# Turning x1 behind the second batch's scores in a fused attention and expert kernel, with the last residual on VectorE

## The chip, the cores and the metric

The kernel runs on one core of a Trainium2 chip. The metric is the device time of one execution in microseconds. The engines are TensorE (PE; its weight loads are listed as PEld), VectorE (DVE), ScalarE (ACT), GpSimd (POOL) and SyncE (SP, which issues most DMAs). Each works through its own instructions in order and waits for the others by semaphores.

## The reference

There are 16 batches of 128 tokens with 256 features, and a context of the same shape. Two layers are computed:

```
q = layernorm(x);  k = v = ctx
ig, fg = concat(q, k, v) @ igate_kernel + igate_bias, ... @ fgate_kernel + fgate_bias      # 8 heads
per head (32 features), mLSTM:
  log_D = (cumsum of log_sigmoid(fg), differences, lower triangle) + ig.T
  D = exp(log_D - rowmax);  C = (q @ k.T / sqrt(32)) * D
  h = C / (max(|C.sum(-1)|, exp(-rowmax)) + 1e-6) @ v
h = h * rsqrt(mean(h^2 over the head) + 1e-6)
x1 = x + h

t = layernorm(x1);  route = argmax(softmax(t @ switch_w + switch_b));  8 experts
out = x1 + prob_max * (gelu(t @ w1[e] + b1[e]) @ w2[e] + b2[e])      # e is the token's expert
```

## The kernel before

**Stages.** Up to about 38 us the kernel norms x, turns q and the context into columns, and computes the gates. Then comes the attention loop (to about 151 us), a tail that ends with the last router logits (about 165 us), a routing calculation on VectorE (to about 182 us), and then 23 tiles of 128 tokens, sorted by expert, through the two expert products (to the end). The change touches the loop and the tail.

**The loop.** The batches are handled in pairs, and `attention(i)` for i = 0 to 7 (`PAIRS` = 8) is written once for each engine. The loops are unrolled, and the order of the calls in each engine's `attention` is the order of its queue. Batch 2i has q = 0 and batch 2i+1 has q = 1. In one iteration:

- TensorE: `scores(i, 0)` writes exponents (L900, L902) and scores (L910) of batch 2i; `route(i-3)` multiplies the normed columns of an earlier pair by the router's weights (L936); `sums(i)` adds up squares (L891); `turn_x1(i-2)` transposes x1 of pair i-2 in four transposes (L948), after a wait for `x1_ready`; `values(i-1, 1)` multiplies by v for the second batch of the pair before (L927); then `scores(i, 1)` and `values(i, 0)`.
- ScalarE: `decays` turns exponents into decays (L724, two per batch). `squares(i+1, j)` sums the squares of half of the next expert's weights (L700). `hi(i, h)` writes half of expert i's weights, scaled, in f16 (L732). `x1_cols(i-2)` copies the turned x1 out of PSUM (L739). `square_heads` (L745), `rms` (L751, L754) and `rstd` (L672, L674) belong to the norms.
- VectorE: `products` (L1180) multiplies scores by decays; `scale(i)` reads the logits (L1239) and makes the f16 scale of the next weights (L1257 to L1263); `after_heads(i-1)` gives `divide` (L1200 to L1208, it writes `heads`) and `sum_squares` (L1216); `stats_x1(i-2)` takes the statistics of x1 (L1227, L1231); `lo(i, h)` writes the f16 remainder of the weights (L1249).
- GpSimd: `spread_queries` for the two batches of the next pair (L586, four copies a batch), and then `residual(i-1)`, which multiplies `heads` by the rms (L567) and adds it to x (L574), so that x1 of pair i-1 is ready.
- SyncE: loads of the exponents' parts, of v and of expert weights (1 MB each half), stores of x1, and for batches 12 to 15 loads of the columns that were put aside in DRAM (`late_load`, into `late_cols`). The weight load of the last expert waits until batch 11 has been scored.

These waits hold the pieces together: `rms(i-1)` is followed by `residual(i-1)` on GpSimd, `turn_x1(i-1)` on TensorE and `x1_cols(i-1)` on ScalarE. `divide(j)` of VectorE waits for `heads_done` (values of both batches), and, before it writes `heads`, for x1 of pair j-1. `squares(e, 0)` waits for `sums(e-1)`, and `sums(e)` for `squares(e, 1)`. The bank that holds the turned x1 is free once `x1_cols` has copied it; the copy's target is free once the route before has read it.

**The tail.** After the loop TensorE does the last values product, then route(5), turn_x1(6), route(6), turn_x1(7), route(7). Between them `idle(n, bank)` issues n products of 128x512 whose results nothing reads. ScalarE and VectorE follow with the statistics, the copy, the rms and the logits of the last two pairs. `scales()` on VectorE makes ten small arrays for the expert stage. The residual of pair 7 is done by GpSimd.

Of the kernel before, what the change touches and what calls it, by code (L numbers as in the profile page):

```python
# [21 lines left out]
ALU = mybir.AluOpType  # L22
# [8 lines left out]
P = 128  # L31
NH = 8
HD = 32
# [8 lines left out]
def xattn_ffn_kernel(nc, x, ctx_in, ig_w, ig_b, fg_w, fg_b, sw_w, sw_b, w1, b1, w2, b2, out):  # L42
# [28 lines left out]
    with ExitStack() as stack:  # L71
# [279 lines left out]
        def has(n, low, high):  # L351

            return not isinstance(n, int) or low <= n < high
# [174 lines left out]
        def _(pool):  # L528
# [34 lines left out]
            def residual(j):  # L563

                by_head = heads.rearrange("p q (h d) -> p (q h) d", h=NH)
                pool.wait_ge(rms_ready, j + 1)
                nc.gpsimd.tensor_tensor(  # L567
                    by_head, by_head,
                    head_rms[:].rearrange("p q h -> p (q h)").unsqueeze(2).broadcast_to([P, 2 * NH, HD]),
                    ALU.mult).then_inc(heads_normed, 1)  # L570
                pool.wait_ge(heads_normed, j + 1)
                pool.sem_inc(waited[1], 1)
                two = rows[:, at(2 * j, 2), 0:D]
                nc.gpsimd.tensor_tensor(two, two, heads, ALU.add).then_inc(x1_ready, 1)  # L574
# [19 lines left out]
            for i in range(PAIRS):  # L594
# [3 lines left out]
                if i >= 1:  # L598
                    residual(i - 1)
                    pool.wait_ge(x1_ready, i)  # L600
            residual(PAIRS - 1)


            pool.wait_ge(heads_done, B)
# [50 lines left out]
        def _(act):  # L655
# [100 lines left out]
            def attention(i):  # L756
                decays(2 * i, 0)
                if isinstance(i, int) and i == 0:
                    hi(0, 1)
                if has(i, 2, PAIRS):  # L760
                    x1_cols(i - 2)
                if has(i, 0, E - 1):
                    squares(i + 1, 0)
                if has(i, 1, PAIRS):
                    hi(i, 0)
                decays(2 * i + 1, 1)
                if has(i, 1, PAIRS):
                    square_heads(i - 1)
                    hi(i, 1)
                if has(i, 0, E - 1):  # L770
                    squares(i + 1, 1)
                if has(i, 1, PAIRS):
                    rms(i - 1)
                if has(i, 2, PAIRS):
                    rstd(i - 2 + PAIRS)
# [39 lines left out]
        def _(pe):  # L815
# [136 lines left out]
            def attention(i):  # L952
                scores(i, 0)
                if has(i, 1, PAIRS):
                    pe.wait_ge(logits_read, i)
                if has(i, 3, PAIRS):
                    route(i - 3)
                if has(i, 1, PAIRS):
                    sums(i).then_inc(logits_done, 1)
                if has(i, 2, PAIRS):  # L960
                    turn_x1(i - 2)
                if has(i, 1, PAIRS):
                    values(i - 1, 1)
                scores(i, 1)
                values(i, 0)

            sums(0).then_inc(logits_done, 1)
# [5 lines left out]
            pe.wait_ge(decay_ready, KC * B)  # L973
            idle(6, 0)
            values(PAIRS - 1, 1)
            for j, n, m in ((PAIRS - 3, 0, 0), (PAIRS - 2, 2, 5), (PAIRS - 1, 2, 0)):
                idle(n, 0)
                pe.wait_ge(logits_read, j + 3)
                route(j).then_inc(logits_done, 1)
                if j + 1 < PAIRS:  # L980
                    idle(m, 0)
                    turn_x1(j + 1)
# [90 lines left out]
        def _(dve):  # L1073
# [169 lines left out]
            def late_logits(j):  # L1243
                dve.wait_ge(logits_done, j + 4)
                take_logits(j).then_inc(logits_read, 1)
# [54 lines left out]
                attention(i)  # L1300


            divide, sum_squares = after_heads(PAIRS - 1)
            late_logits(PAIRS - 3)
            stats_x1(PAIRS - 2)
            divide()
            sum_squares()
            late_logits(PAIRS - 2)
            scales()
            stats_x1(PAIRS - 1)  # L1310
            late_logits(PAIRS - 1)


# [178 lines left out]
```

## Time and profile before

| | |
|---|---|
| median of 3 runs | 338.12 us (337.96 to 339.83) |
| the profiled execution | 336.01 us |
| its span in the trace | 334.2 us |
| mean granted clock of TensorE | 0.948 of full |
| busy: PE, DVE, ACT, POOL | 88%, 74%, 54%, 41% of the span |
| idle of ScalarE ahead of L739 | 21.7 us in 7 waits |
| idle of VectorE ahead of L1200 | 19.1 us in 7 waits |
| the attention loop's last L1249 starts at | 149.31 us |
| the last router logits (L1239) start at | 165.23 us |

The span runs from the first to the last instruction in the trace; the execution's own time has some 1.8 us around it. Times in the trace count from the span's start. "Idle before" of a row is how long the engine had nothing running ahead of that row, and behind the arrow stands the instruction that ended the wait.

### The profile page before, as it was taken

The page shows a single profiled execution, that of the slowest core. Times are in us where ns is not written, and L with a number is a line of the kernel's source. Part 1 is how long each engine was busy: PE and PEld are TensorE (multiplying, and loading weights), DVE is VectorE, ACT ScalarE, POOL GpSimd, SP SyncE. Part 2 cuts the span into 40 slices and gives each one's busy share as a digit, 9 for nine tenths or more (in the row PEclk, how much of TensorE's full clock was granted, in tenths as well). Part 3 has the DMA queues.
Part 4 walks back from the last instruction along what each step waited for, and adds up shares of the span by engine and source line. Part 5 has one row for each costly group of instructions (what it writes and reads, how often), then busy time and mean ns, then how long its engine had stood idle before and what let it go on. Part 6 is the DMA issues. An engine that isn't in the chain of part 4 may idle for free.

```text
span 334.2 us, 8109 instructions
## 1 busy us (share of the span) xinstructions
PE 295.1 (88%) x2408; PEld 207.0 (62%) x2408; DVE 247.4 (74%) x631; ACT 180.9 (54%) x353; POOL 135.5 (41%) x155
## 2 busy tenths in 40 slices
PE   7898889697978879795897889999999999999990
PEld 3896445374555645564443577777777778777760
DVE  4674564958869678596787578898998989888761
ACT  5555686795979779462200155554445554545530
POOL 7300061638455551504405713455453545323243
PEclk9999997979999995998597899999999999999997
DMA  6899487527371192111250420323122231311100
GB/s 157 281 345 380 113 280 252 192 96 267 77 274 36 49 293 62 43 50 63 82 201 3 153 95 23 59 38 49 40 38 52 33 46 32 47 19 22 22 9 0
DMA packets 30708, 36.56 MB, mean 109 GB/s; under 512 B 6016, under 2 KB 26688, under 8 KB 30544
## 3 DMA queue, kind: packets, MB, share of 16 engines
q1 hardware_dynamic: 23824, 29.82, 26.9%
q0 software_dynamic: 4416, 5.15, 9.5%
q10 hardware_dynamic: 2432, 1.11, 1.1%
q8 instruction: 23, 0.38, 0.4%
q14 instruction: 13, 0.11, 0.1%
HBM read 28.50 MB, written 8.47 MB: 111 GB/s over the span
## 4 chain that ended last, share of the span: by engine, by line
PE 56%; DVE 12%; ACT 8%; POOL 6%; DMA 6%; issue 6%; POOLq 1%; DVEq 0%; SPq 0%; ACTq 0%
PE psum L1020 19%; PE psum L1039 18%; PE psum L927 4%; PE psum L848 4%; POOL shared L567 3%; PE psum L910 3%; ACT shared L700 3%; ACT weights L732 2%; POOL rows L574 2%; DMA shared<-decay_dram 2%; DMA shared<-late_dram 2%; PE psum L948 2%; PE psum L1007 1%; DVE shared L1367 1%; PE psum L902 1%
## 5 line engine op out<-in xcount | busy, mean ns | idle before, releaser
L803 ACT ACTIVATE shared<-psum,b_cols,gelu_scale 128x128 f32<-128x128 f32 x184 | 69.1, 456 | 85.1 <-PE psum L1020 85.1
L1020 PE MATMUL psum<-shared,weights 128*128 128x128 f16 x1104 | 93.2, 222 | 2.6 <-DVE shared L1412 2.6
L1020 PEld LDWEIGHTS psum<-shared,weights 128*128 x1104 | 78.4, 99 | 26.2 <-issue 4.3
L1039 PE MATMUL psum<-weights,shared 128*128 x368 | 87.7, 327 | 1.0
L641 POOL DMA_INDIRECT out_dram<-shared,scatter_now x23 | 41.6, 1807 | 63.7 <-DVE shared L1442 63.0
L586 POOL COPY shared<-weights 32x256 f32<-32x256 f32 x48 | 26.9, 560 | 56.9 <-PE psum L910 53.9
L1249 DVE SCALAR_TENSOR_TENSOR weights<-weights,weight_scale 128x2048 f16<-128x2048 f32 x16 | 37.6, 2347 | 2.4 <-ACT weights L732 2.4
L927 PEld LDWEIGHTS psum<-shared 128*128 128x128 f32 x256 | 32.6, 203 | 5.1 <-issue 4.4
L1422 DVE SCALAR_TENSOR_TENSOR shared<-shared,hidden_scale 128x512 f16<-128x512 f32 x46 | 34.6, 751 | 1.6
L927 PE MATMUL psum<-shared 128*128 128x96 f32 x256 | 33.1, 286 | 0.3 <-DVE shared L1180 0.3
L732 ACT ACTIVATE weights<-weights,weight_scale 128x2048 f16<-128x2048 f32 x16 | 31.9, 1996 | 2.4 <-DVE weight_scale L1263 2.4
L700 ACT ACTIVATE shared<-weights 128x2048 f16<-128x2048 f32 x16 | 30.5, 1905 | 3.1 <-PE psum L891 3.1
L1039 PEld LDWEIGHTS psum<-weights,shared 128*128 128x128 f16 x368 | 26.7, 98 | 7.1 <-issue 2.4
L819 PE MATMUL psum<-mask,identb 128*128 128x512 bf16 x116 | 30.6, 417 | 0.0
L628 POOL DMA_INDIRECT shared<-x_dram,gather_now x19 | 20.3, 1071 | 17.3 <-DVE shared L1405 10.0
L1419 DVE TENSOR_SCALAR shared<-shared,hidden_scale 128x512 f16<-128x512 f32 x46 | 22.4, 488 | 5.9 <-ACT shared L803 5.0
L1180 DVE SCALAR_TENSOR_TENSOR shared<-psum,shared 128x512 f32<-128x512 f32 x32 | 20.8, 684 | 7.3 <-PE psum L910 4.7
L910 PE MATMUL psum<-shared,weights 128*128 128x512 f32 x48 | 25.5, 656 | 0.0
L567 POOL TENSOR_TENSOR shared<-shared,head_rms 128x512 f32<-128x512 f32 x8 | 12.9, 1610 | 23.5 <-ACT head_rms L754 23.4
L948 PE MATMUL psum<-ident,rows 128*128 128x128 f32 x32 | 5.7, 305 | 17.7 <-POOL rows L574 17.7
L819 PEld LDWEIGHTS psum<-mask,identb 128*128 128x128 bf16 x116 | 12.4, 109 | 13.4 <-issue 3.8
L724 ACT ACTIVATE shared<-psum 128x512 f32<-128x512 f32 x32 | 17.5, 587 | 1.7 <-PE psum L902 1.6
(190 smaller groups left out, 387.8 us busy)
## 6 DMA issues: line engine op xcount, KB each, us to landing
weights<-in_L_ffn_w_dram SPq DMA_DIRECT2D x16, 1024.0 KB, 7.7
x_dram<-rows SPq DMA_DIRECT2D x8, 258.0 KB, 2.7
rows<-in_x_dram SPq DMA_DIRECT2D x8, 256.0 KB, 6.1
shared<-in_ctx_dram SPq DMA_DIRECT2D x8, 256.0 KB, 5.5
shared<-in_ctx_dram SPq DMA_DIRECT2D x16, 128.0 KB, 2.0
out_dram<-rows SPq DMA_DIRECT2D x1, 2048.0 KB, 8.0
late_dram<-weights ACTq DMA_DIRECT2D x4, 256.0 KB, 6.0
shared<-late_dram SPq DMA_DIRECT2D x4, 256.0 KB, 7.7
```

The source lines that it names most:

```text
L586: nc.gpsimd.tensor_copy(q_diag[own, b % 2, :].rearrange("p (k c) -> p k c", k=KC)[:, :, P * g:P * (g + 1)], columns_at(b)[own, 0:D].rearra ...
L641: pool.indirect_dma_start(out=out_f, out_offset=bass.IndirectOffsetOnAxis(ap=scatter_now[:, u:u + 1], axis=0), in_=y_tile[:, u % 2, :], in ...
L700: nc.scalar.activation(junk, raw(e)[:, HALF * j:HALF * (j + 1)], ACT.Square, accum_out=partial_sums[:, j:j + 1]).then_inc(sq_done, 1)
L732: nc.scalar.activation(part(e, W1HI + HALF * h, HALF), raw(e)[:, HALF * h:HALF * (h + 1)], ACT.Copy, scale=scale_of(e, h)).then_inc(hi_rea ...
L803: ins = nc.scalar.activation(hidden[:, q, P * c:P * (c + 1)], hidden_ps[q][c // 4][:, P * (c % 4):P * (c % 4 + 1)], ACT.Gelu_apprx_tanh, b ...
L819: nc.tensor.matmul(psum[:, bank, :], stationary, moving, start=True, stop=True)
L910: nc.tensor.matmul(score_ps[k], columns_at(b)[:, D + P * k:D + P * (k + 1)], q_diag[:, b % 2, G * P * k:G * P * (k + 1)], start=True, stop ...
L927: last = nc.tensor.matmul(target, decay[:, q, P * h:P * (h + 1)], moving, start=True, stop=True)
L1020: last = nc.tensor.matmul(hidden_ps[q][c // 4][:, P * (c % 4):P * (c % 4 + 1)], part(e, w_at + F * k + P * c, P), tok_cols[:, q, P * (KC * ...
L1039: last = nc.tensor.matmul(out_, hid16[:, q, FC * P * j + P * c:FC * P * j + P * (c + 1)], w, start=(c == 0 and j == 0), stop=(c == FC - 1 ...
L1249: nc.vector.scalar_tensor_tensor(part(e, W1LO + HALF * h, HALF), raw(e)[:, HALF * h:HALF * (h + 1)], scale_of(e, h), part(e, W1HI + HALF * ...
L1422: nc.vector.scalar_tensor_tensor(hid16[:, q, FC * P + a:FC * P + b], hidden[:, q, a:b], hidden_scale[:, ds(e, 1)], hid16[:, q, a:b], ALU.m ...
```

## The change

It makes three edits, all in the order of work:

1. In `attention(i)`, TensorE's `turn_x1(i-2)` moves from before `values(i-1, 1)` to behind `scores(i, 1)`; ScalarE's `x1_cols(i-2)` moves from behind the first `decays` to behind `hi(i, 1)`.
2. The residual of the last pair moves from GpSimd to VectorE. There it stands behind `late_logits(6)`, and `stats_x1(7)` now follows it at once, ahead of `scales()`.
3. In the tail, 16 and not 5 unread products stand between route(6) and turn_x1(7).

```diff
@@ GpSimd
                 if i >= 1:
                     residual(i - 1)
                     pool.wait_ge(x1_ready, i)
-            residual(PAIRS - 1)
@@ ScalarE, attention(i)
                 decays(2 * i, 0)
                 if isinstance(i, int) and i == 0:
                     hi(0, 1)
-                if has(i, 2, PAIRS):
-                    x1_cols(i - 2)
                 if has(i, 0, E - 1):
                     squares(i + 1, 0)
...
                 if has(i, 1, PAIRS):
                     square_heads(i - 1)
                     hi(i, 1)
+                if has(i, 2, PAIRS):
+                    x1_cols(i - 2)
                 if has(i, 0, E - 1):
                     squares(i + 1, 1)
@@ TensorE, attention(i)
                 if has(i, 1, PAIRS):
                     sums(i).then_inc(logits_done, 1)
-                if has(i, 2, PAIRS):
-                    turn_x1(i - 2)
                 if has(i, 1, PAIRS):
                     values(i - 1, 1)
                 scores(i, 1)
+                if has(i, 2, PAIRS):
+                    turn_x1(i - 2)
                 values(i, 0)
@@ TensorE, tail
-            for j, n, m in ((PAIRS - 3, 0, 0), (PAIRS - 2, 2, 5), (PAIRS - 1, 2, 0)):
+            for j, n, m in ((PAIRS - 3, 0, 0), (PAIRS - 2, 2, 16), (PAIRS - 1, 2, 0)):
@@ VectorE
+            def residual(j):
+                by_head = heads.rearrange("p q (h d) -> p (q h) d", h=NH)
+                dve.wait_ge(rms_ready, j + 1)
+                nc.vector.tensor_tensor(
+                    by_head, by_head,
+                    head_rms[:].rearrange("p q h -> p (q h)").unsqueeze(2).broadcast_to([P, 2 * NH, HD]),
+                    ALU.mult).then_inc(heads_normed, 1)
+                dve.wait_ge(heads_normed, j + 1)
+                two = rows[:, 2 * j:2 * j + 2, 0:D]
+                nc.vector.tensor_tensor(two, two, heads, ALU.add).then_inc(x1_ready, 1)
+
             divide, sum_squares = after_heads(PAIRS - 1)
             late_logits(PAIRS - 3)
             stats_x1(PAIRS - 2)
             divide()
             sum_squares()
             late_logits(PAIRS - 2)
+            residual(PAIRS - 1)
+            stats_x1(PAIRS - 1)
             scales()
-            stats_x1(PAIRS - 1)
             late_logits(PAIRS - 1)
```

## Rows read from the trace of the kernel before

**Rows 1.** Waits between 66 and 151 us: who waited for whom, total, times, longest.

```profile
ACT shared L739 <- PE psum L948: 18.0, 6, 4.9
DVE head_norm L1200 <- PE psum L927: 18.2, 6, 4.1
```

**Rows 2.** Timeline of ScalarE: start, duration, line, shapes, idle before it.

```profile
85.15 1.99 ACT L732 ACTIVATE weights<-weights,weight_scale 128x2048 f16<-128x2048 f32 x1
...
92.30 0.30 ACT L751 ACTIVATE head_rms<-head_rms,eps_col 128x16 f32<-128x16 f32 x1
...
93.19 1.06 ACT L724 ACTIVATE shared<-psum 128x512 f32<-128x512 f32 x2
96.59 0.60 ACT L739 ACTIVATE shared<-psum 128x512 f32<-128x512 f32 x1 [2.34 <-PE psum L948]
```

**Rows 3.** Timeline of TensorE in the loop.

```profile
82.07 0.66 PE L948 MATMUL psum<-ident,rows 128*128 128x128 f32 x4 [2.41 <-POOL rows L574]
82.56 1.92 PE L927 MATMUL psum<-shared 128*128 128x96 f32 x16
84.32 0.38 PE L900 MATMUL psum<-mask,identb 128*128 128x512 bf16 x1
...
85.59 1.98 PE L910 MATMUL psum<-shared,weights 128*128 128x512 f32 x4
...
95.90 0.66 PE L948 MATMUL psum<-ident,rows 128*128 128x128 f32 x4 [2.47 <-POOL rows L574]
...
128.48 3.75 PE L910 MATMUL psum<-shared 128*128 128x512 f32 x4
```

**Rows 4.** Timeline of VectorE in the loop.

```profile
93.80 1.29 DVE L1180 SCALAR_TENSOR_TENSOR shared<-psum,shared 128x512 f32<-128x512 f32 x2 [0.22 <-ACT shared L724]
...
95.52 0.35 DVE L1263 TENSOR_SCALAR weight_scale<-exponent 128x2 int32<-128x2 int32 x1
98.35 0.24 DVE L1200 SCALAR_TENSOR_TENSOR head_norm<-psum,exp_negmax 128x8 f32<-128x8 f32 x2 [2.48 <-PE psum L927]
```

**Rows 5.** Two lines of VectorE over the span: shortest, median and longest; and the mean.

```profile
L1263 DVE TENSOR_SCALAR weight_scale<-exponent x8: 169/343/918, 38.0 to 138.6; 128x2 int32<-128x2 int32 x8
...
L1249 DVE SCALAR_TENSOR_TENSOR weights<-weights,weight_scale 128x2048 f16<-128x2048 f32 x16 | 37.6, 2347 | 2.4 <-ACT weights L732 2.4
```

**Rows 6.** Timeline of GpSimd in the same iteration.

```profile
87.73 3.41 POOL L586 COPY shared<-weights 32x256 f32<-32x256 f32 x4 [3.91 <-PE psum L910]
93.00 1.48 POOL L567 TENSOR_TENSOR shared<-shared,head_rms 128x512 f32<-128x512 f32 x1 [1.86 <-ACT head_rms L754]
94.66 1.18 POOL L574 TENSOR_TENSOR rows<-rows,shared 128x512 f32<-128x512 f32 x1 [0.18 <-POOL shared L567]
```

**Rows 7.** DMA issues at 117.49 and 120.10 us: KB, us to landing.

```profile
weights<-in_L_ffn_w_dram SPq DMA_DIRECT2D x1, 1024.0 KB, 4.9
...
shared<-late_dram SPq DMA_DIRECT2D x1, 256.0 KB, 7.1
```

**Rows 8.** Timeline of ScalarE and GpSimd beside those loads.

```profile
124.73 1.90 ACT L700 ACTIVATE shared<-weights 128x2048 f16<-128x2048 f32 x1
...
127.34 1.74 POOL L586 COPY shared<-shared 32x256 f32<-32x256 f32 x4 [3.85 <-issue]
```

**Rows 9.** Windows view, 124 to 140 us: busy by engine, granted clock, DMA share, GB/s.

```profile
124.00:140.00 16.00, 14.08 (x60) 8.12 (x58) 10.99 (x24) 11.49 (x16) 6.04 (x10) 0.79 0.28 85
```

**Rows 10.** Timeline of TensorE in the tail.

```profile
147.13 1.46 PE L819 MATMUL psum<-mask,identb 128*128 128x512 bf16 x6
...
158.04 2.34 PE L819 MATMUL psum<-mask,identb 128*128 128x512 bf16 x5
161.30 1.12 PE L948 MATMUL psum<-ident,rows 128*128 128x128 f32 x4 [0.92 <-POOL rows L574]
...
163.19 2.00 PE L936 MATMUL psum<-router_w,shared 128*128 128x96 f32 x8
```

**Rows 11.** Timeline of GpSimd in the tail.

```profile
158.84 1.05 POOL L567 TENSOR_TENSOR shared<-shared,head_rms 128x512 f32<-128x512 f32 x1 [4.93 <-ACT head_rms L754]
160.07 1.18 POOL L574 TENSOR_TENSOR rows<-rows,shared 128x512 f32<-128x512 f32 x1 [0.18 <-POOL shared L567]
```

## The prediction

> **What bounds the kernel now.** I read the chain that ended last first: past 185 us it is TensorE alone, in the expert tiles, which the change does not touch. The stage it touches is the attention loop, so I then read who waits for whom between 66 and 151 us. Two sums are almost equal there [rows 1]: ScalarE stood 18.0 us, in six places, ahead of the copy of the turned x1 (L739), and VectorE stood 18.2 us, in six places, for the last values product before it can divide (L1200). Then the timelines of one iteration, engine by engine. An iteration lasts 13.83 us: TensorE's turn starts at 82.07 and again at 95.90 [rows 3]. In it ScalarE idles once, 2.34 us, until the turn of x1 is done [rows 2]; TensorE idles once, 2.47 us, until GpSimd has added x1 [rows 3]; VectorE idles 2.48 us, until the values product that TensorE has queued behind that turn [rows 4]. So no engine is full. Without those waits ScalarE has 13.83 - 2.34 = 11.49 us of work per iteration, TensorE 11.36, VectorE 11.35.
>
> The cause is a ring through two in-order queues. ScalarE's rms of pair j comes last in its iteration (92.30); only then can GpSimd multiply and add (93.00 to 94.48, 94.66 to 95.84 [rows 6]), TensorE turn (95.90), and ScalarE copy (96.59) and go on to its next long work. rms to copy to next rms is the whole iteration.
>
> **The moves in the loop.** turn_x1(i-2) goes behind scores(i,1), x1_cols(i-2) behind hi(i,1). Nothing is added: four transposes, one copy, no DMA. What is queued behind the turn now is values(i,0), then the next scores. What is queued behind x1_cols is squares(i+1,1), the rms and the rstd, and for the squares waits the sum that frees TensorE's next values(i,1).
>
> I laid one iteration out anew, times relative to this one's ScalarE start (93.19, decays). TensorE's scores, route and sums end at 93.4 as before; values(i,1) now starts there and not at 96.39, and ends 95.2 (16 products in 1.8 [rows 3]). VectorE ends its products at 95.0 and its scales at 95.87 [rows 4] and can divide at once and not at 98.35: 2.48 gained. Its write into heads needs GpSimd's add of the pair before, ready at 95.84, and comes 1.04 after the divide's start, so the add has 1 us of slack. ScalarE: decays to 94.15, squares to 96.05, then the f16 weights, whose scale VectorE has at 95.87: no wait, but only 0.2 us to spare. Weights to 97.95, decays, head squares and weights to 101.3. The turn is ready by then: values to 95.2, exponents' and scores' matmuls 3.1 more (84.32 to about 87.4 in the old order, so 98.3), turn 98.7; x1_cols finds it 2.6 us early. The x1 that it turns was added before 96. Squares to 103.7, rms and rstd to 104.6: the next decays start 11.4 after the last. Three engines are then within 0.3 us of full, and an iteration costs 11.5 and not 13.8.
>
> Over the loop that is the waits of rows 1. The first (i=2) and last iterations hold longer ones (up to 4.9 and 4.1) that go too: by VectorE, whose last weight product ends the loop, 18.2.
>
> What is taken back. (1) Small VectorE operations now meet GpSimd's. L1263 takes 0.17 us alone, 0.34 in the median and 0.92 at worst [rows 5]; at 95.52 it ended at 95.87, with GpSimd's add (95.84). In the new order the add ends a little after that operation's place, and GpSimd's copies fall beside the divide, where VectorE used to stand idle. Bounds per iteration: 0, and 0.75 (0.92 - 0.17) with a copy's 0.43 more. I take 0.15 for five iterations, 0.8 in all, since the add will overlap it by only some 0.3 more than now; upper bound 1.18 x 5 = 5.9.
>
> The Trainium skill (SBUF — State Buffer, "SBUF: two separate sides") speaks against packing these engines tighter: VectorE and GpSimd share a port pair as an exclusive lock, and the loser blocks for the whole instruction. The trace agrees: four copies take 1.74 us free and 3.41 beside a 2.35 us weight product, and the multiply ran 1.48 beside its tail and 1.05 free [rows 6, 8, 11]. By that rule GpSimd would need, at worst, its own work plus both weight products in an iteration, 3.5 + 2.2 + 4.7 = 10.4 us [rows 5, 6, 8], still under 11.5, so the sum stays.
>
> (2) The last weight load. Its first MB landed 4.9 us after issue [rows 7]; squares(7,0) ran at 124.73 [rows 8]. It is issued after values(5,0), now 0.5 us later in TensorE's order, while ScalarE asks 2.8 us sooner after its decays (the wait of 2.34 and the copy's 0.5): it comes just in time, 0 to 0.3 us. Were it as slow as the queue's median of 7.7 us on the page, 2.8 us.
>
> (3) late_cols. Its first load landed 7.1 us after issue behind that weight load [rows 7], and GpSimd's copies for it came at 127.34 [rows 8], ahead of the next residual in GpSimd's queue. In the new order TensorE needs them about 9.5 us after the issue (7.1 + 1.7 for the copies, or 2.3 more if the weight product locks them out): 0 to 1.5 us, taken as 0 as there is VectorE work beside it.
>
> (4) TensorE now has no spare time, so its clock counts. Between 124 and 140 us the mean granted clock was 0.79 [rows 9] and four score matmuls took 3.75 us for 1.98 [rows 3]; ScalarE's iteration stayed 13.8 all the same. A mean of 0.79 over 16 us is 6.7 us at 1.2 and not 2.4 GHz, and in the new order such a stretch costs 3.4 us. It followed a wait of TensorE, and these waits go; I take 0.
>
> Loop: -18.2 + 0.8 = -17.4; bounds -18.2, and -18.2 + 5.9 + 2.8 + 1.5 + 3.4 = -4.6.
>
> **The tail.** Up to the last turn all keeps its distances. Then residual(7) on VectorE: two operations of 128x512 f32. On GpSimd they ran from 158.84 to 161.25 [rows 11]. On VectorE 0.65 each, by the products of the same size (two in 1.29 [rows 4]); bounds 0.4 and GpSimd's own 1.05 and 1.18. x1 ready at 160.1 and not 161.25: -1.15. The scales move behind the last statistics: 10 tiny operations under the wait for the router product, which GpSimd no longer slows; 0.
>
> But idle(16) now stands between route(6) and the last turn. Five of these products ran from 158.04 at 1.2 GHz at 0.43 each, six took 1.46 at 2.4 GHz, or 0.215 each [rows 10]. Sixteen take 3.4 to 6.8 us and the turn can't start before 161.5 or 164.9, where it started at 161.30 after x1. What then follows (turn, copy, two idle, route) ran at 1.2 GHz and took 3.9 us, to 165.2 [rows 10]. At full clock I make it 2.2 (turn 0.6, copy 0.6, route 1.0). So the logits come at 163.7 with the full clock throughout (-1.5), at 168.8 with the low one (+3.6), and at about 165.4 if the clock rises in the middle of the sixteen. TensorE fell to the low clock after two gaps which stay, and the sixteen products are 3 us more of unbroken work; I take the middle, 0.
>
> **Sum.** -17.4 + 0 on the profiled execution's 336.01 us (span 334.2): 318.6. The median of the runs is 338.12, 0.6% above it; the same -17.4 there gives 320.7.
>
> **Rivals.** (A) As above, a gain of 14 us or more: 0.70. Own range 318 to 324.
> (B) The waits go but one of the now full engines loses part: two low-clock stretches (3.4 each) with the slow tail (3.6), or the lock's upper bound with a late last load (5.9 + 2.8). 17.4 less 8 to 10, a gain of 7 to 9: 329 to 331; with one low stretch and the slow tail 327.7. For it: three engines within 0.3 us and no slack at the scale. Against it: the waits that preceded low clocks go. 0.19.
> (C) The change does not do what it says: the turn was not what VectorE waited for, and another wait (a v_tile or exponent load queued on SP behind the weights) takes its place at once. Then 337 to 339, within 0.5%. Against: the loads of an iteration are issued some 9 us ahead of use even in the short one. 0.04.
> (D) Slower. The change makes a new ring: squares(i+1,1), sum, values(i,1), scores, turn, x1_cols, squares. At 2.4 GHz: 1.9 + 0.3 + 1.8 + 3.1 + 0.6 + 0.5 = 8.2 us, hidden. With TensorE at 1.2 GHz throughout: 1.9 + 0.6 + 3.5 + 6.2 + 1.0 + 0.6 = 13.8, no shorter than the old 13.83, and the tail adds 3.6: 341.7. It decides once TensorE is at the low level for nearly all of the loop; the stretch of rows 9 has it for 6.7 us of 16. 0.05. The remaining 0.02 is a gain of 2 to 7 us for reasons I can't place.
>
> 0.5% (1.7 us) is about what a measurement of this kernel can tell from no change. Faster: A, B and the rest, 0.91; same: C, 0.04; slower: D, 0.05. Range 317 to 330: below, locks at nothing and the fast tail (318.4) and the runs' own scatter; above, most of B.
>
> **What would show it.** Right: iterations of 11.4 to 11.8 us between ScalarE's decays; L739's wait on L948 gone from the loop; L1200's under 0.5 us each; TensorE busy over 97% of the loop, clock 1.0; the loop's end (last L1249) some 17 us sooner; residual L567 and L574's last pair gone from GpSimd, two operations of 0.65 on VectorE. Wrong: a new wait at the f16 weights (L732) on VectorE's scale, at L910 on GpSimd's copies or on decay_dram, L1263 or the divide at twice its time, a granted clock of 0.5 inside the loop, or the last turn after 163.

## The result, and the profile after

The changed kernel took 316.57 us (median of 4 runs, 314.67 to 317.19); the kernel before took 338.40 beside it (4 runs, 337.96 to 339.83). The ratio is 0.934, 95% interval 0.929 to 0.939: 21.8 us faster, where 17.4 were forecast, and 0.43 us below the range. Over the whole study the kernel before ran 47 times, with a median of 337.2 us, and the changed kernel 8 times, with 316.9: 20.3 us. The first three runs of before, against which the forecast was made (338.12), lay 0.9 us above that longer median. The two profiled executions, 336.01 and 315.95 us, differ by 20.06.

Those 20.06 us can be placed by four points that both traces have: the first `decays` of iteration i=2, the last f16 remainder (L1249 before, L1248 after), the last logits, and the end. The changed kernel has one line less ahead of these, so its numbers are lower by one.

| stretch | before | after | gained |
|---|---|---|---|
| start to the decays of i=2 | 63.54 | 62.65 | 0.9 |
| to the last f16 remainder | 85.77 | 67.35 | 18.4 |
| to the last router logits | 15.92 | 15.88 | 0.0 |
| to the end of the span | 168.97 | 168.32 | 0.65 |

The waits between 60 and 132 us (who waited for whom, total, times, longest), which answer to [rows 1]:

```profile
POOL shared L567 <- ACT head_rms L753: 18.3, 6, 7.0
...
DVE shared L1179 <- ACT shared L723: 1.7, 5, 0.5
ACT weights L731 <- DVE weight_scale L1262: 1.7, 2, 1.5
```

Neither the copy (now L738) nor the divide (now L1199) waits for TensorE any more. The largest waits left on ScalarE and VectorE are 1.7 us each. Only GpSimd still has a long wait; it is the engine with room (10.58 us busy of 16, below). ScalarE's timeline of one iteration, for [rows 2]:

```profile
85.71 1.07 ACT L723 ACTIVATE shared<-psum 128x512 f32<-128x512 f32 x2
86.67 1.91 ACT L699 ACTIVATE shared<-weights 128x2048 f16<-128x2048 f32 x1
88.47 0.20 ACT L699 ACTIVATION_READ_ACCUMULATOR shared<-weights 128x1 f32 x1
88.56 2.00 ACT L731 ACTIVATE weights<-weights,weight_scale 128x2048 f16<-128x2048 f32 x1
...
93.82 0.61 ACT L738 ACTIVATE shared<-psum 128x512 f32<-128x512 f32 x1
...
97.09 1.07 ACT L723 ACTIVATE shared<-psum 128x512 f32<-128x512 f32 x2
```

No row has a bracket: ScalarE has no gap. The six iterations start at 62.65, 74.33, 85.71, 97.09, 108.47 and 120.14, so they last 11.4 to 11.7 us, where before they lasted 13.8 to 14.9. TensorE, for [rows 3]:

```profile
85.57 2.00 PE L926 MATMUL psum<-shared 128*128 128x96 f32 x16
...
88.68 1.99 PE L909 MATMUL psum<-shared,weights 128*128 128x512 f32 x4
90.50 0.60 PE L947 MATMUL psum<-ident,rows 128*128 128x128 f32 x4
90.94 1.92 PE L926 MATMUL psum<-shared 128*128 128x96 f32 x16
...
117.66 1.98 PE L909 MATMUL psum<-shared 128*128 128x512 f32 x4 [0.91 <-POOL shared L586]
```

The turn (L947) is done at 91.10 and the copy takes it at 93.82, 2.7 us later. The last row is the one wait left in the loop, 0.91 us for the late columns. VectorE and GpSimd, for [rows 4 and 6]:

```profile
88.05 0.30 DVE L1262 TENSOR_SCALAR weight_scale<-exponent 128x2 int32<-128x2 int32 x1
88.26 0.23 DVE L1199 SCALAR_TENSOR_TENSOR head_norm<-psum,exp_negmax 128x8 f32<-128x8 f32 x2
...
90.90 2.46 DVE L1248 SCALAR_TENSOR_TENSOR weights<-weights,weight_scale 128x2048 f16<-128x2048 f32 x1
```

```profile
85.52 1.43 POOL L567 TENSOR_TENSOR shared<-shared,head_rms 128x512 f32<-128x512 f32 x1 [2.36 <-ACT head_rms L753]
87.14 1.19 POOL L574 TENSOR_TENSOR rows<-rows,shared 128x512 f32<-128x512 f32 x1 [0.18 <-POOL shared L567]
...
90.82 3.71 POOL L586 COPY shared<-weights 32x256 f32<-32x256 f32 x4 [0.69 <-PE psum L909]
```

The scale (L1262) ends at 88.35 and ScalarE takes it at 88.56; GpSimd's add (L574) ends at 88.33. The windows view (length; busy time of PE, PEld, DVE, ACT, POOL with instructions; granted clock of TensorE as a share of full speed, DMA share, GB/s), in the loop and in the tail, for [rows 9]:

```profile
84.00:100.00 16.00, 15.78 (x93) 10.70 (x92) 15.16 (x36) 15.88 (x27) 10.58 (x13) 1.00 0.46 162
...
130.00:146.00 16.00, 13.09 (x68) 8.73 (x68) 10.48 (x36) 4.05 (x13) 5.14 (x8) 0.79 0.10 34
```

TensorE was busy 98.6% of the first stretch at the full clock, ScalarE 99%, VectorE 95%. The tail, TensorE and then VectorE, for [rows 10 and 11]:

```profile
138.73 4.80 PE L818 MATMUL psum<-mask,identb 128*128 128x512 bf16 x15
143.36 0.60 PE L947 MATMUL psum<-ident,rows 128*128 128x128 f32 x4
...
144.74 1.10 PE L935 MATMUL psum<-router_w,shared 128*128 128x96 f32 x8 [0.35 <-ACT shared L738]
```

```profile
139.43 0.69 DVE L1305 TENSOR_TENSOR shared<-shared,head_rms 128x512 f32<-128x512 f32 x1
140.16 0.69 DVE L1311 TENSOR_TENSOR rows<-rows,shared 128x512 f32<-128x512 f32 x1
...
145.88 0.36 DVE L1238 SCALAR_TENSOR_TENSOR logits<-psum,rows,router_bias 128x8 f32<-128x8 f32 x2 [1.90 <-PE psum L935]
```

x1 is ready at 140.85. The turn starts at 143.36, behind the unread products: these, and not x1, set the time of the last logits.

### The profile page after: what moved, and what is told of

Same layout as the page of the kernel before. It is cut to its first block, busy times and chain, and to the rows that moved or that the text cites. A ratio compares the mean times of both kernels' runs of the same rounds, so it can differ in the third digit from the quotient of the medians.

```text
span 314.2 us, 8118 instructions
## 1 busy us (share of the span) xinstructions
PE 285.6 (91%) x2407; PEld 202.6 (64%) x2419; DVE 247.7 (79%) x633; ACT 180.3 (57%) x353; POOL 135.3 (43%) x153
## 4 chain that ended last, share of the span: by engine, by line
PE 64%; DVE 12%; DMA 6%; POOL 4%; issue 4%; ACT 4%; POOLq 1%; DVEq 0%; SPq 0%; ACTq 0%
PE psum L1019 20%; PE psum L1038 19%; PE psum L909 6%; PE psum L926 4%; PE psum L847 4%; POOL shared L586 3%; DMA shared<-decay_dram 3%; PE psum L818 2%; PE psum L935 2%; PE psum L901 2%; DMA weights<-in_L_ffn_w_dram 2%; DVE shared L1378 2%; PE psum L1006 2%; PE psum L899 1%; DMA out_dram<-shared,scatter_now 1%
## 5 line engine op out<-in xcount | busy, mean ns | idle before, releaser
L586 POOL COPY shared<-weights 32x256 f32<-32x256 f32 x48 | 27.9, 582 | 44.6 <-PE psum L909 40.8
L1248 DVE SCALAR_TENSOR_TENSOR weights<-weights,weight_scale 128x2048 f16<-128x2048 f32 x16 | 38.0, 2377 | 2.4 <-ACT weights L731 2.4
L926 PE MATMUL psum<-shared 128*128 128x96 f32 x256 | 31.4, 276 | 0.4 <-DVE shared L1179 0.4
L926 PEld LDWEIGHTS psum<-shared 128*128 128x128 f32 x256 | 30.0, 192 | 1.9 <-issue 1.0
L627 POOL DMA_INDIRECT shared<-x_dram,gather_now x19 | 20.0, 1054 | 17.4 <-DVE shared L1416 10.7
L909 PE MATMUL psum<-shared,weights 128*128 128x512 f32 x48 | 23.7, 616 | 0.3
L723 ACT ACTIVATE shared<-psum 128x512 f32<-128x512 f32 x32 | 17.4, 588 | 2.2 <-PE psum L901 2.1
L567 POOL TENSOR_TENSOR shared<-shared,head_rms 128x512 f32<-128x512 f32 x7 | 10.7, 1523 | 18.4 <-ACT head_rms L753 18.3
L1445 DVE SCALAR_TENSOR_TENSOR shared<-psum,y_scale,shared 128x256 f32<-128x256 f32 x23 | 11.1, 484 | 8.7 <-PE psum L1038 6.5
```

The lines of the kernel that those rows point to most:

```text
L586: nc.gpsimd.tensor_copy(q_diag[own, b % 2, :].rearrange("p (k c) -> p k c", k=KC)[:, :, P * g:P * (g + 1)], columns_at(b)[own, 0:D].rearra ...
L909: nc.tensor.matmul(score_ps[k], columns_at(b)[:, D + P * k:D + P * (k + 1)], q_diag[:, b % 2, G * P * k:G * P * (k + 1)], start=True, stop ...
L926: last = nc.tensor.matmul(target, decay[:, q, P * h:P * (h + 1)], moving, start=True, stop=True)
L1248: nc.vector.scalar_tensor_tensor(part(e, W1LO + HALF * h, HALF), raw(e)[:, HALF * h:HALF * (h + 1)], scale_of(e, h), part(e, W1HI + HALF * ...
```

## The experiments

All times are medians beside runs of the kernel before on the same chip. Theory R (ring) says that both moves of the loop are needed and bring about 18 us, and that the tail's edits are near nothing. Its rivals give the gain to TensorE's clock, to one of the two moves, or to the tail.

**The two moves of the loop alone, twice.** The residual of pair 7 stays on GpSimd, the five products stay.

```diff
 # ScalarE
-                if has(i, 2, PAIRS):
-                    x1_cols(i - 2)          # behind decays(2 * i, 0)
...
                     hi(i, 1)
+                if has(i, 2, PAIRS):
+                    x1_cols(i - 2)
 # TensorE
-                if has(i, 2, PAIRS):
-                    turn_x1(i - 2)          # behind sums(i)
...
                 scores(i, 1)
+                if has(i, 2, PAIRS):
+                    turn_x1(i - 2)
```

> The two moves in the loop alone; the last residual stays on GpSimd and the tail keeps its five products. If the ring through rms, residual, turn and copy was the whole cost, this gains what the whole change gains, to within 1 us: 316 to 318 us, iterations of 11.4 us between ScalarE's first decays, no wait ahead of the copy of x1. If the edits of the tail carry the part of the gain that was not forecast (21.8 us measured, 17.4 forecast), it stays at 319 to 321.

> The two moves alone, with more rounds. 315.5 to 316.5 us. If 4.4 us more than forecast is real on every chip, 21 to 22 us under the kernel before; if 1.8 of it is the draw of that comparison, 20.0 to 20.5 us; against the kernel before kept busy, 17 to 18 us, the gain without the clock.

Measured 316.03 us (ratio 0.937, 0.931 to 0.944) and 315.58 (0.934, 0.930 to 0.939). All of the gain is in the two moves. From the last remainder to the last logits their traces take 14.80 and 15.31 us, where the two traces of the changed kernel have 15.88 and 15.52. So the same code can differ by half a microsecond there.

**The tail's edits alone.** The loop is in the old order.

```diff
 # GpSimd
-            residual(PAIRS - 1)
 # TensorE
-            for j, n, m in ((PAIRS - 3, 0, 0), (PAIRS - 2, 2, 5), (PAIRS - 1, 2, 0)):
+            for j, n, m in ((PAIRS - 3, 0, 0), (PAIRS - 2, 2, 16), (PAIRS - 1, 2, 0)):
 # VectorE
             late_logits(PAIRS - 2)
+            residual(PAIRS - 1)
+            stats_x1(PAIRS - 1)
             scales()
-            stats_x1(PAIRS - 1)
```

> The two edits of the tail on the old order of the loop. The last x1 is ready 1.1 us sooner, and sixteen products hold the turn. The two traces of the changed loop, with and without these edits, differ by 1.1 us in the tail to the edits' disadvantage, so 0 to 2 us slower than the kernel before, within what its scatter of some 3 us either way can show. If they carried part of the gain, 334 us or below.

Measured 335.46 us (331.56 to 337.38) beside 336.76: not to be told from no change. Its trace shows a tail of 13.89 us, though, where the kernel before has 15.92. All sixteen products ran at the high clock there:

```profile
157.51 3.62 PE L818 MATMUL psum<-mask,identb 128*128 128x512 bf16 x15
160.96 0.60 PE L947 MATMUL psum<-ident,rows 128*128 128x128 f32 x4
```

They took 3.62 us, and 4.80 in the changed kernel, and the turn came 0.5 us behind x1 and not 2.5.

**The turn moved alone.**

```diff
 # TensorE only; ScalarE's x1_cols stays behind decays(2 * i, 0)
-                if has(i, 2, PAIRS):
-                    turn_x1(i - 2)
...
                 scores(i, 1)
+                if has(i, 2, PAIRS):
+                    turn_x1(i - 2)
```

> Only TensorE's turn moves; ScalarE's copy stays ahead of its squares. Two-queue theory: the copy now waits for values, scores and turn, so an iteration is the ring copy 0.5, squares 1.9, weights 1.9, decays 1.0, head squares 0.5, weights 1.9, squares 1.9, sum 0.3, values 1.8, exponents and scores 3.1, turn 0.6 = 15.4 us less overlap of up to 1: six iterations 1 us or so longer than before, 342 to 348 us. Rival, that the turn's place in TensorE's queue is what cost the time: most of the gain, below 325 us.

Measured 355.81 us, ratio 1.058 (1.052 to 1.064): 19 us slower, twice the upper end of what I expected. Its waits (60 to 165 us), then ScalarE's and TensorE's timeline:

```profile
ACT shared L739 <- PE psum L948: 43.5, 6, 9.0
...
DVE weights L1249 <- ACT weights L732: 25.3, 5, 5.4
...
PE psum L900 <- ACT shared L724: 16.4, 5, 3.3
```

```profile
85.28 0.60 ACT L739 ACTIVATE shared<-psum 128x512 f32<-128x512 f32 x1 [6.07 <-PE psum L948]
```

```profile
90.28 0.58 PE L900 MATMUL psum<-mask,identb 128*128 128x512 bf16 x1 [3.28 <-ACT shared L724]
```

The copy stands ahead of all of ScalarE's work and now waits for a turn behind the scores: 43.5 us. I had left out one edge. TensorE's next exponents (L900) wait for the second batch's decays (L724), which are behind that copy. The ring then holds TensorE too, which stood 16.4 us and ran part of the loop at the low clock (granted clock 0.54 between 105 and 120 us). Iterations lasted 16.2 to 20.5 us.

**The copy moved alone.**

```diff
 # ScalarE only; TensorE's turn_x1 stays behind sums(i)
-                if has(i, 2, PAIRS):
-                    x1_cols(i - 2)
...
                     hi(i, 1)
+                if has(i, 2, PAIRS):
+                    x1_cols(i - 2)
```

> Only ScalarE's copy moves; TensorE still turns x1 ahead of the values product. Two-queue theory: TensorE and VectorE still wait for x1, but the ring no longer holds ScalarE's squares and weights ahead of the copy: divide 1.7, head squares 0.5, weights 1.9, copy 0.5, squares 1.9, rms 0.5, residual 2.9, turn 0.6, values 1.9 = 12.4 us, or by VectorE's own queue 12.7: some 1.1 us an iteration less than 13.8, about 331 us. Rival, that ScalarE's copy is harmless where it stands: 338 us.

Measured 336.27 us, ratio 0.997 (0.992 to 1.001): nothing, where 331 us were expected. The iterations were still 13.80 us. GpSimd, VectorE and TensorE in one of them:

```profile
91.35 2.43 POOL L567 TENSOR_TENSOR shared<-shared,head_rms 128x512 f32<-128x512 f32 x1 [0.91 <-ACT head_rms L754]
```

```profile
90.54 2.34 DVE L1249 SCALAR_TENSOR_TENSOR weights<-weights,weight_scale 128x2048 f16<-128x2048 f32 x1
```

```profile
95.20 0.66 PE L948 MATMUL psum<-ident,rows 128*128 128x128 f32 x4 [2.45 <-POOL rows L574]
```

ScalarE's rms is earlier, but GpSimd's multiply now falls beside VectorE's remainder and takes 2.43 us and not 1.05. The turn waits as long as before. The ring closes over VectorE: divide, sum of squares, remainder, multiply, add, turn, values, divide.

**The same, with the remainder out of the multiply's way.** VectorE's `lo(i - 1, 1)` goes behind `scale(i)`.

```diff
                     scale(i)
+                    lo(i - 1, 1)
...
                 sum_squares()
-                lo(i, 1)
+                if i == PAIRS - 1:
+                    lo(i, 1)
```

> The copy-only kernel, whose iteration stayed at 13.8 us, with VectorE's second f16 remainder moved from before GpSimd's residual to the place where VectorE waits for the values product. In the copy-only trace the residual's multiply took 2.43 us beside that remainder, and 1.05 us is its time alone. If VectorE's queue and that lock-out close the ring (turn and values 2.5, divide 1.7, statistics 1.0, remainder 2.2, products 1.2, sum 0.6, rms 0.8, residual 3.8), the iteration falls by 1.4, to 12.4 us, and six of them give about 328 us. If TensorE's wait has another cause, it stays at 13.8 and 336 us.

Measured 326.99 us, ratio 0.974 (0.963 to 0.986); the iteration in the middle is 12.67 us. GpSimd, then TensorE:

```profile
91.29 1.05 POOL L567 TENSOR_TENSOR shared<-shared,head_rms 128x512 f32<-128x512 f32 x1 [1.36 <-ACT head_rms L754]
```

```profile
93.75 0.66 PE L948 MATMUL psum<-ident,rows 128*128 128x128 f32 x4 [1.28 <-POOL rows L574]
```

The multiply is at 1.05 us again, 1.38 less, and TensorE's wait is 1.17 shorter. So the lock-out (GpSimd's operation held up beside VectorE's) is an edge of the ring.

**TensorE kept busy in the old order.** Products that nothing reads stand in TensorE's wait ahead of the turn: eight of them (`idle(8, 6)`) in five of the six waits, and then eleven in all six.

```diff
+                if has(i, 2, PAIRS):
+                    idle(11, 6)
                 if has(i, 2, PAIRS):
                     turn_x1(i - 2)
```

> The kernel before, with eight unread products of 128x512 (1.7 us at full clock) in TensorE's wait for x1 in iterations 3 to 7. The ring stays. If the part that was not forecast comes from low-clock stretches that the waits of the old order bring (the profiled execution before ran 2.4 us under its median), this ends at 336 us or below with no low granted clock between 75 and 150 us, and its runs scatter less. If the clock has no part in it, 338 to 339 us.

> The kernel before with eleven unread products (2.4 us at full clock) in each of its six waits for x1, so that TensorE never stands still there. If low-clock stretches brought on by those waits are the gain that was not forecast, 332 to 334 us and no granted clock of 0.5 in the loop after the first turn. If the clock has little part in it, 336 to 337 us.

Measured 333.46 us (0.994, 0.989 to 0.998) and 329.81 (0.978, 0.974 to 0.983). The products do no work and still bring 3 and 8 us. The windows view of the eleven-product kernel, of the stretches in which the kernel before had a clock of 0.88 (62 to 76) and 0.79 [rows 9], and its waits:

```profile
62.00:76.00 14.00, 13.60 (x72) 8.19 (x74) 11.31 (x24) 11.20 (x15) 7.64 (x11) 1.00 0.50 172
...
124.00:140.00 16.00, 14.93 (x87) 9.98 (x90) 11.49 (x24) 12.48 (x18) 7.32 (x10) 1.00 0.29 95
```

```profile
ACT shared L739 <- PE psum L948: 15.0, 6, 2.9
DVE head_norm L1202 <- PE psum L927: 14.9, 6, 2.5
```

The middle iterations remain at 13.8 us, so the clock isn't what makes the ring. But each of the two equal waits is 3.0 to 3.3 us shorter than in [rows 1], and none is longer than 2.9. The long ones (4.9 and 4.1) came with the low clock. The second load of late columns waits for the scores, which ran at half speed [rows 3, 3.75 us]: it was issued 12.16 us after the first, and 8.99 with eleven products. GpSimd's copies wait for it; here before the change:

```profile
135.07 2.43 POOL L586 COPY shared<-shared 32x256 f32<-32x256 f32 x4 [5.98 <-DMA shared<-late_dram]
```

That wait is 2.9 us with eleven products and 0.7 with eight. Counted from the first load, these copies end at 17.40 us before and at 15.27 with eleven products: 2.13 us, which is what the last iteration gained. From i=2 to the last remainder this trace takes 82.09 us, before 85.77, after 67.35. So of the loop's 18.4 us in these traces, 3.7 are the low clock and 14.7 the ring at full clock. The medians are near that: moves alone against this kernel, 14.2 us, where I had expected 17 to 18, and 22.2 against before on that chip. The median of this kernel gains 8.0, not 3.7. 43 executions of before give part of a reason: their mean granted clock ran from 0.922 to 0.971, and a line through them falls 1.6 us for each 0.01 more. The profiled one had 0.948 and their median is 0.941, which makes 1.1 us. Two more parts lie in the traces: the kept-busy kernel's profiled execution (332.78, the slowest of its six) reached i=2 at 65.45, 1.9 us later than that of the kernel before and ahead of any of these products, and its tail took 14.79 us for 15.92. By the line, the rise of the median granted clock from 0.940 to 0.974 on that chip is worth an estimated 5.5 of the 8 us. How much of the 8 is the clock is thus not shown, since only profiled executions have a trace.

**Half the squares.** Is ScalarE the new bound? This kernel leaves out half of each expert weight's sum of squares.

```diff
-                nc.scalar.activation(junk, raw(e)[:, HALF * j:HALF * (j + 1)], ACT.Square,
+                nc.scalar.activation(junk[:, 0:HALF // 2], raw(e)[:, HALF * j:HALF * j + HALF // 2], ACT.Square,
```

> The changed kernel with each of ScalarE's sums of squares over half of its elements (that half is left out of the weights' scales): 0.85 us less per sum, 1.7 per iteration. If ScalarE alone sets the 11.38 us of an iteration, it falls to about 9.7 and the time to 306. If all three engines are full, it falls by no more than 0.3 us, and the time to 315 at most.

Measured 316.10 us, the same as the changed kernel. The middle iteration went from 11.38 to 11.22 us, though ScalarE has some 1.7 us less to do. It now waits (60 to 130 us):

```profile
ACT weights L731 <- DVE weight_scale L1262: 6.8, 5, 2.2
```

Freed, ScalarE waits for VectorE's scale at once: the next bound lies 0.16 us below, and relief on ScalarE alone is worth nothing. The loop as a whole, from i=2 to the last remainder, even took 68.12 us for 67.35, as ScalarE also waited 2.2 us for a weight load that it now asked for sooner. Relief on VectorE or TensorE was not tried.

**Five products in the tail again**, on top of the change, with the changed kernel beside it once more.

```diff
-            for j, n, m in ((PAIRS - 3, 0, 0), (PAIRS - 2, 2, 16), (PAIRS - 1, 2, 0)):
+            for j, n, m in ((PAIRS - 3, 0, 0), (PAIRS - 2, 2, 5), (PAIRS - 1, 2, 0)):
```

> The changed kernel once more, as the measure for the three beside it. 315 to 318 us; if the part of the gain that was not forecast is scatter of the kernel before, its ratio to the kernel before differs between chips by up to 0.007 while its own time stays within 1 us.

> The change with five and not sixteen products ahead of the last turn. In the trace the last turn starts 2.5 us after x1 is ready, held by the sixteen products. If they cost what they hold up, the logits come 1.1 us sooner (turn, copy and route still at the low clock) to 2.5 us sooner (full clock): 314 to 315.5 us. Rival, that they earn it back by a fuller clock further on: equal to the changed kernel or slower.

Measured 317.05 us for the changed kernel and 315.28 with five products. TensorE in the latter:

```profile
138.97 2.20 PE L818 MATMUL psum<-mask,identb 128*128 128x512 bf16 x5
141.29 0.66 PE L947 MATMUL psum<-ident,rows 128*128 128x128 f32 x4
```

The turn now starts with x1 (ready at 141.24 in this trace). From the last remainder to the last logits it is 13.89 us, with sixteen products 15.88 and 15.52: they cost 1.6 to 2.0 us in these traces and 1.8 in the median, with runs that barely overlap (315.44 to 317.91 and 314.79 to 315.81). But the tail's edits on the old loop also took 13.89 us, with all sixteen at the high clock. So the price of sixteen is set by the clock that they meet, which differed from trace to trace.

**Both last residuals on VectorE.** residual(6) too goes to VectorE, ahead of `stats_x1(6)`; the last remainder goes behind the last statistics; `scales()` goes into the wait for the gathered rows; 5 or 12 products.

```diff
-                if i >= 1:
+                if 1 <= i < PAIRS - 1:
                     residual(i - 1)          # GpSimd
...
-                lo(i, 1)
+                if i < PAIRS - 1:
+                    lo(i, 1)
...
-            late_logits(PAIRS - 3)
+            residual(PAIRS - 2)
             stats_x1(PAIRS - 2)
+            late_logits(PAIRS - 3)
...
             stats_x1(PAIRS - 1)
-            scales()
+            lo(E - 1, 1)
             late_logits(PAIRS - 1)
...
+            scales()
             dve.wait_ge(route_ready, 1)
```

> Further along the same way: the residual of pair 6 also on VectorE, ahead of the last f16 remainder of the weights, which moves behind the last statistics, and the ten scales move to the wait for the gathered rows. In the trace GpSimd takes 4.0 us from rms to x1 of pair 6, locked out by that remainder; VectorE would take 1.4. With that and the 2.3 us of the remainder off the path the logits come about 4 us sooner: 311 to 313 us. Rival: the remainder, still ahead of the last logits, takes back 1 us; or VectorE's scales delay GpSimd's gathers by up to 2: 314.

> The same with twelve products ahead of the last turn. If the unread products only hold the turn up, 0.5 to 2 us slower than with five (2.6 us of them at full clock against a wait of about 3.3 us for x1, 5.1 at the low one). If keeping TensorE at the high clock pays, equal or up to 1 us faster.

Measured 313.84 and 312.70 us (ratio 0.930, 0.924 to 0.936). The first missed its 311 to 313. The second has the best median of the study, 4.3 us under the changed kernel on the same chip; that twelve products beat five is not shown, as in both traces the last logits come 15.95 us after the last but one remainder. VectorE and TensorE with twelve:

```profile
141.90 2.32 DVE L1248 SCALAR_TENSOR_TENSOR weights<-weights,weight_scale 128x2048 f16<-128x2048 f32 x1
144.14 0.35 DVE L1238 SCALAR_TENSOR_TENSOR logits<-psum,rows,router_bias 128x8 f32<-128x8 f32 x2
```

```profile
140.90 0.66 PE L947 MATMUL psum<-ident,rows 128*128 128x128 f32 x4 [0.54 <-DVE rows L1312]
...
142.34 1.10 PE L935 MATMUL psum<-router_w,shared 128*128 128x96 f32 x8 [0.35 <-ACT shared L738]
```

The route ends at 143.44 and the logits wait for the remainder until 144.14. So that remainder was next put into the wait for the gathered rows, and `scales()` back ahead of the last logits; ten products.

```diff
             stats_x1(PAIRS - 1)
-            lo(E - 1, 1)
+            scales()
             late_logits(PAIRS - 1)
...
-            scales()
+            lo(E - 1, 1)
             dve.wait_ge(route_ready, 1)
```

> Both last residuals on VectorE with ten unread products, the scales ahead of the last logits and the last f16 remainder in the wait for the gathered rows. In the trace of the kernel with twelve products that remainder held the last logits 0.7 us past the route's end. If it fits in the 3.5 us wait unseen, 0.7 us faster than that kernel, 312 us; if it locks GpSimd's first gathers out for its 2.3 us, 1.5 us slower, 314.

Measured 317.89 us (315.69 to 319.03), slower than the one before it. GpSimd's first gather, in this kernel and then in the one before it:

```profile
158.45 3.22 POOL L627 DMA_INDIRECT shared<-x_dram,gather_u  x1 [3.40 <-DVE gather_u L1392]
```

```profile
160.76 1.25 POOL L627 DMA_INDIRECT shared<-x_dram,gather_u  x1 [3.41 <-DVE gather_u L1392]
```

The remainder ran on VectorE from 158.20 to 160.55, and the gather beside it took 2.0 us longer. The 0.7 us were not gained either: counted from the last but one remainder, the logits came 0.23 us sooner, because the scales stand ahead of them again and the last of these starts only at 141.74. From the logits to the end this trace takes 172.07 us, the other 168.56. Of these 3.5 us the gather is 2.0. The other 1.5, and the rest of the 5.2 us between the medians, stay open.

## Why the time came out below the range

The ring was right; sizes failed, and with them the reading of what the clock cost the old order. The gain was 4.4 us over the forecast. Term (1), the lock, was put at 0.8 us and measured nothing. The stretches ahead of i=2 and behind the last logits were put at nothing without a reason and gave 0.9 and 0.65. And the gain read from one profiled execution was set against a median that lay further above its own profiled execution before the change (2.4 us) than after it (0.6).

**The ring** was right. The waits at L739 and L1200 are gone together, and the two single moves show that it was one ring: one move alone brings nothing or costs 19 us, both bring 20. What I had not seen are two of its edges (the decays behind the copy, and the lock-out of GpSimd's multiply). They don't matter once both moves are made, and they spoiled my forecasts for each move alone.

**The iteration laid out anew** held nearly to the tenth: 11.4 forecast, 11.38 measured; the turn 2.6 us ahead of the copy, 2.7 measured; 0.2 us to spare at the scale, 0.21 measured; the add 1 us ahead of the write into heads, 0.96 measured (88.33 to 89.29). TensorE was to be busy over 97% of the loop: it was 98.6% from 84 to 100 us, but 93.6% from 100 to 120, where it waits for the late columns and the trace lacks some matmuls, and 96.4% from 62 to 130.

**Term (1), the lock, 0.8 us, was mis-sized: it measured nothing.** L1262 took 0.33, 0.30, 0.28, 0.27 and 0.17 us in the last five iterations, and before the change 0.66, 0.35, 0.34, 0.34 and 0.17. GpSimd's add (87.14 to 88.33) ends together with the scale's operation, where I had it run on. It is GpSimd that gives way, as before: four copies took 3.71 us beside a remainder, and it had time for them. Together with the waits (18.4 against the 18.2 I took) this is 1.0 us of the miss.

**Terms (2) and (3)**: the last weight load cost 0.18 us (0 to 0.3 forecast) and the late columns 0.91 us (0 to 1.5 forecast, and taken as 0, since VectorE had work beside it).

**Term (4), the clock.** As a loss of the new order it was taken as 0 and measured 0: the granted clock was 1.00 from 62 to 130 us. **What failed is the reading that the low clock had cost the old order nothing, as ScalarE's iteration "stayed 13.8 all the same".** I looked at one iteration that holds a low-clock stretch; its price came in the next one, the last, through the late columns. In all the price was 0.6, 1.0 and 2.1 us, in the first two and the last iteration, as the kept-busy kernel shows. Products without a use take 3.7 us off the loop's trace, and 8 us off the median by ways that are in part open. The sum over the profiled execution was hardly hurt, as the 18.2 us of waits held the long ones too. But I read them as waits of the ring, set the bound of the gain at 18.2, and so gave the range's low end nothing for work outside those waits that also ran at the low clock. The start of the stage, 0.9 us earlier, is of this kind: the score block at about 50 us took 3.65 us before and 1.98 after. It isn't owed to the change, since executions of every order begin i=2 anywhere from 60.7 to 65.5 us.

**The tail**: 0 forecast, 0.04 measured, and that this came out is in part luck. The residual's two operations took 0.69 us each (0.65 forecast), and in this execution the sixteen products ended "in the middle": the turn is 2.5 us behind x1. Another trace of the changed kernel has 0.4 us less, and the same tail on the old loop is 2.0 us shorter than before, past my bound for the high clock (-1.5). That the middle is a loss against five products I had not worked out.

**Base.** Of the 4.4 us between 17.4 and 21.8, the traces hold 2.6: 1.0 in the loop, 0.9 at its start, 0.65 behind the logits, 0.04 in the tail. What makes the 0.65 is open: over the traces with the same code there, that stretch runs from 168.20 to 168.97 us, so it may be scatter. The other 1.8 is that the first runs of before lay 2.4 us over their profiled execution and those of after 0.6. With all 47 and 8 runs the gain is 20.3, and nearly all of this last part is gone: it was the draw of the runs. The range failed by 0.43 us because it stopped where the gain of the profiled execution stopped, with nothing for the executions' own scatter of 2 us and more on either side.

**The rivals.** C is out, since no wait of that size took the place of the old ones on ScalarE or VectorE. B and D needed a low clock or a lock on a full engine inside the loop; the granted clock there was 1.00 from 62 to 130 us. The low clock did cost, but in the old order, and so on the side of the gain.

By the Trainium skill (SBUF — State Buffer, "SBUF: two separate sides"), VectorE and GpSimd take a shared port pair as an exclusive lock, which spoke against packing them tighter. The runs agree (2.43 us for the multiply beside a remainder, 1.05 free). In the changed order the lock falls where GpSimd has room.

## What to carry to other kernels

When two or three engines show equal waits in every iteration, look for one ring through their queues. Follow each engine's queue as an edge, with everything that stands behind the waiting instruction, before costing a move, and move all instructions that close the ring in one step: one of two may bring nothing or cost as much as both gain. Wherever TensorE waits, ask also what the clock costs after the wait, in the longest waits and not in a typical one; a run with unread products in the wait prices it apart from the order. And once three engines are nearly full, taking work off one of them may bring nothing, as here for ScalarE; the tail, where they work one after the other, still had 4.3 us to give.

## What the runs showed of the hardware that I had not expected

- Filling TensorE's waits of about 2.5 us in each iteration with eleven products that nothing reads made the kernel 8 us faster in the median (337.79 us to 329.81), though TensorE was not the bound. The granted clock rose from 0.88 and 0.79 to 1.00 in two stretches of the loop, and 3.7 us of the gain are seen in the loop's trace.
- Executions of the same kernel differ by up to 10 us (332.2 to 342.0 in 43), and a line on the mean granted clock (0.971 to 0.922) takes up three quarters of that scatter.
- Beside a VectorE operation of 2.35 us with two inputs in SBUF, a gather's issue on GpSimd took 3.22 us, and 1.25 without it.
- Of the sixteen products of 128x512 ahead of the last turn three traces hold fifteen; they took 3.62, 4.57 and 4.80 us, as the granted clock had it (1.00 in the first, 0.75 in the last), and the tail around them 13.89, 15.52 and 15.88 us.
